# Issuing the loop's matmuls as halves of 256 columns in a gated attention kernel

**Trace summary.** The page is one execution under the profiler, slowest core; times in us unless marked ns, Lnnn a source line. Parts: engine busy times, 40 slices in busy tenths (PEclk is TensorE's granted clock), DMA queues, the critical chain, the costliest instruction groups (busy, mean ns, idle before and its releaser), DMA issues.

```text
span 233.3 us, 4212 instructions
## 1 busy us (share of the span) xinstructions
PE 226.8 (97%) x1189; PEld 187.1 (80%) x1189; DVE 211.2 (91%) x467; ACT 184.1 (79%) x422; POOL 166.3 (71%) x166
## 2 busy tenths in 40 slices
PE   7899999999999999999999999999999999999994
PEld 4667888888888888888888888888888888888892
DVE  4999799999989899898989989898998989899875
ACT  2697878979698797969878796997969699787961
POOL 3786458779595877959687696858869588844751
PEclk9999999999999999999999999999999999999999
DMA  7500000102100040100301012010401001001002
GB/s 213 180 0 1 3 1 0 45 4 79 56 16 29 0 135 0 45 0 0 135 0 45 0 53 81 0 45 0 135 0 45 0 0 45 0 4 45 32 16 90
DMA packets 5880, 9.21 MB, mean 39 GB/s; under 512 B 624, under 2 KB 2032, under 8 KB 5872
## 3 DMA queue, kind: packets, MB, share of 16 engines
q1 hardware_dynamic: 5440, 8.59, 10.9%
q10 hardware_dynamic: 432, 0.52, 0.6%
HBM read 4.92 MB, written 4.19 MB: 39 GB/s over the span
## 4 chain that ended last, share of the span: by engine, by line
PE 93%; DVE 3%; DMA 1%; ACT 1%; issue 0%; POOL 0%; DVEq 0%
PE front_ps L346 23%; PE score_ps L346 19%; PE ffn_ps L346 14%; PE probsT_ps L425 12%; PE gate_ps L346 10%; PE up_ps L346 9%; PE ffn_ps L478 3%; PE front_ps L356 3%; DMA x_all<-in_x 1%; DVE stats L1048 0%; DVE stats L1073 0%; DVE stats L924 0%; DVE sgT L1027 0%; PE probsT_ps L346 0%; POOL rstd L227 0%
## 5 line engine op out<-in xcount | busy, mean ns | idle before, releaser
L272 POOL TENSOR_TENSOR h_lo<-h,h_hi 128x512 fp32r<-128x512 f32 x47 | 60.2, 1295 | 41.6 <-ACT h_hi L715 41.6
L730 ACT ACTIVATE probs<-score_ps,neg_max 128x512 f32<-128x512 f32 x64 | 44.3, 703 | 2.3 <-DVE neg_max L962 2.3
L962 DVE TENSOR_REDUCE neg_max<-score_ps 128x1 f32<-128x512 f32 x64 | 43.3, 679 | 3.2 <-PE score_ps L346 3.2
L957 DVE TENSOR_TENSOR probsT_lo<-probsT_ps,probsT_hi 128x512 fp32r<-128x512 f32 x64 | 43.2, 679 | 0.4 <-ACT probsT_hi L735 0.4
L735 ACT ACTIVATE probsT_hi<-probsT_ps 128x512 fp32r<-128x512 f32 x64 | 38.4, 604 | 1.3 <-PE probsT_ps L425 1.3
L425 PE MATMUL probsT_ps<-ident,probs 128*128 128x128 f32 x256 | 37.6, 273 | 0.4 <-ACT probs L730 0.4
L741 ACT ACTIVATE tanh_g<-gate_ps 128x512 f32<-128x512 f32 x48 | 29.0, 605 | 10.1 <-PE up_ps L346 10.0
L425 PEld LDWEIGHTS probsT_ps<-ident,probs 128*128 128x128 f32 x256 | 31.1, 141 | 7.2 <-ACT probs L730 0.9
L968 DVE SCALAR_TENSOR_TENSOR act_g<-tanh_g,gate_ps 128x512 f32<-128x512 f32 x48 | 32.8, 683 | 2.5 <-ACT tanh_g L741 2.0
L725 ACT ACTIVATE scaled<-ffn_ps,recip 128x128 f32<-128x128 f32 x60 | 17.1, 371 | 20.9 <-PE ffn_ps L478 20.9
L975 DVE TENSOR_TENSOR h<-up_ps,act_g 128x512 f32<-128x512 f32 x48 | 32.8, 684 | 0.6
(11 more groups left out here) (125 smaller groups left out, 520.8 us busy)
## 6 DMA issues: line engine op xcount, KB each, us to landing
x_all<-in_x SPq DMA_DIRECT2D x15, 256.0 KB, 2.8
out_dram<-x_all SPq DMA_DIRECT2D x15, 256.0 KB, 2.0
out_dram<-x_all SPq DMA_DIRECT2D x2, 128.0 KB, 1.7
wg_i<-in_w_gate_t ACTq DMA_DIRECT2D x1, 192.0 KB, 3.2
wu_i<-in_w_up_t ACTq DMA_DIRECT2D x1, 192.0 KB, 4.0
wd_i<-in_w_down_t SPq DMA_DIRECT2D x1, 192.0 KB, 3.9
x_all<-in_x ACTq DMA_DIRECT2D x1, 128.0 KB, 3.0
x_all<-in_x SPq DMA_DIRECT2D x1, 128.0 KB, 2.8
```

Source lines behind the costliest of these rows:

```text
L272: nc.gpsimd.tensor_tensor(h_lo[p][j][:, :], h[j][:, :], h_hi[p][j][:, :].bitcast(F32), ALU.subtract).then_inc(h_lo_ready[j], 1)
L730: nc.scalar.activation(probs[i][:, :], score_ps[i % 2][:, :], ACT.Exp, bias=neg_max[p][:, i:i + 1], accum_out=row_sum[p][:, i:i + 1]).then ...
L957: nc.vector.tensor_tensor(probsT_lo[p][:, :, s], probsT_ps[i % 2][:, :].rearrange("p (k t) -> p k t", k=TILES), probsT_hi[p][:, :, s].bitc ...
L962: nc.vector.tensor_reduce(neg_max[p][:, i:i + 1], score_ps[i % 2][:, :], AX.X, ALU.max, negate=True).then_inc(max_done[i], 1)
```

**Timings so far.**

- time, median of 3 runs: 235.9 us (235.61 to 236.1)
- the profiled execution: 235.31 us, its span 233.3 us
- TensorE matmuls (PE): 226.8 us busy, 97%, 1189 matmuls
- TensorE weight loads (PEld): 187.1 us, 80%, 1189 loads
- VectorE (DVE): 211.2 us, 91%
- ScalarE (ACT): 184.1 us, 79%
- GpSimd (POOL): 166.3 us, 71%
- granted TensorE clock: 1.00
- chain of waits, by engine: PE 93%, DVE 3%, DMA 1%, ACT 1%
- matmuls of 512 columns: scores 192, gate and up 188, attention 180, down 90, q 45, VO 45

**Computes.**

```python
xn   = layernorm(x)
s    = softmax((xn @ QK) @ xn.T / sqrt(128)) @ xn @ VO
gate = xn @ wg.T;  up = xn @ wu.T              # hidden size 384
g    = silu((silu(gate) * up) @ wd.T)
x    = x + s * g
```

**Change tried.** All products of the loop except down's are issued in two halves of the columns, within the same bank: first all parts of columns 0 to 255, then all parts of columns 256 to 511. Attention keeps its four calls (k = 0 to 3) at their places; calls 0 and 1 now do the four blocks' sum for the first half of the columns, calls 2 and 3 for the second. The same functions serve the steps written out before and after the loop. No wait and no signal is changed.

```diff
+            def halved_product(ps, parts):
+                for s in halves:
+                    last = product(ps[:, s], [(lhsT, rhs[:, s]) for lhsT, rhs in parts])
+                return last
...
             def project_q(n, p):
...
-                product(front_ps[:, :], [(qk_hi[:, :], xT_hi[p][:, :]), (qk_hi[:, :], xT_lo[p][:, :]),
+                halved_product(front_ps[:, :], [(qk_hi[:, :], xT_hi[p][:, :]), (qk_hi[:, :], xT_lo[p][:, :]),
...
             def scores(b, p, i):
...
-                product(score_ps[i % 2][:, :], [(q_hi[p][:, s], xT_hi[p][:, :]), (q_hi[p][:, s], xT_lo[p][:, :]),
+                halved_product(score_ps[i % 2][:, :], [(q_hi[p][:, s], xT_hi[p][:, :]), (q_hi[p][:, s], xT_lo[p][:, :]),
...
-                product(gate_ps[:, :], [(wg[:, s], xT_hi[p][:, :]), (wg[:, s], xT_lo[p][:, :])])
-                product(up_ps[:, :], [(wu[:, s], xT_hi[p][:, :]), (wu[:, s], xT_lo[p][:, :])]).then_inc(gate_up_done[j], 1)
+                halved_product(gate_ps[:, :], [(wg[:, s], xT_hi[p][:, :]), (wg[:, s], xT_lo[p][:, :])])
+                halved_product(up_ps[:, :], [(wu[:, s], xT_hi[p][:, :]), (wu[:, s], xT_lo[p][:, :])]).then_inc(gate_up_done[j], 1)
...
             def attend(b, p, k):
...
-                last = product(front_ps[:, :], [(xv_hi[p][:, k, :], probsT_hi[p][:, k, :]),
-                                                (xv_hi[p][:, k, :], probsT_lo[p][:, k, :]),
-                                                (xv_lo[p][:, k, :], probsT_hi[p][:, k, :])],
-                               start=k == 0, stop=k == TILES - 1)
+                half, first = k // 2, k % 2 * 2
+                s = halves[half]
+                for t in (first, first + 1):
+                    last = product(front_ps[:, s], [(xv_hi[p][:, t, :], probsT_hi[p][:, t, s]),
+                                                    (xv_hi[p][:, t, :], probsT_lo[p][:, t, s]),
+                                                    (xv_lo[p][:, t, :], probsT_hi[p][:, t, s])],
+                                   start=t == 0, stop=t == TILES - 1)
...
             def project_vo(b):
...
-                product(ffn_ps[:, :], [(vo_hi[:, :], av_hi[:, :]), (vo_hi[:, :], av_lo[:, :]),
+                halved_product(ffn_ps[:, :], [(vo_hi[:, :], av_hi[:, :]), (vo_hi[:, :], av_lo[:, :]),
```

**Forecast.** TensorE was taken as the bound of the loop, priced by start-to-start distances. Attention's gain of 1.2 us against a loss of 3.1 us on the other 470 products gave 1.9 us more, 237.8 us, range 233.0 to 241.5.

**Outcome.** Change in run time: +1.3%.

The changed kernel takes 239.24 us (median of 4, 238.48 to 239.91), beside 235.75 us for the kernel before (median of 4, 235.12 to 236.1): a ratio of 1.013 with an interval of 1.0104 to 1.0156, so it is slower by about 3.5 us, 1.3%. The profiled executions are 237.2 us of span against 233.3.

What follows compares the result with a forecast made beforehand.

Steps and rivals of the forecast that it cites:

- The bound: In the loop TensorE sets the time, busy 97% of the span, its matmuls following each other without a gap.
- The term of the 470 products outside attention: Scores, gate and up, q and VO in halves lose about 6.7 ns each, 3.1 us, if scores and VO follow q and gate.
- The term of attention: Attention's 180 products in halves, at 113 ns a half as at the kernel's end, gain about 6.6 ns each, 1.2 us.
- The other side: All halves run at 113 ns, the 470 gain 3.3 ns each, saving 2.8 us in all, 233.1 us; chance of faster 0.28.

**Why the prediction was right, and where it failed.**

**The bound was right.** The prediction took TensorE as the bound of the loop and priced the change by the distance from start to start, whole against half. TensorE had no gap in a step before or after, and the step grew by 0.191 us (13.736 to 13.926), which made 2.7 us from the first scores to the end. Measured were 3.5 us (235.75 to 239.24 us, ratio 1.013, 1.0104 to 1.0156) against the 1.9 us predicted.

**Main cause.** A half of 256 columns took 117 to 120 ns in most of the loop, where half of a whole matmul takes 114 to 117 (228 to 235 ns for 512 columns), and 84 halves in a step pay for it. Most of the loss lies where the stationary tile (loaded as weights) and the moving tile (streamed past it) begin at the same distance behind a multiple of 256 bytes in SBUF, called equal offsets here. That is so in scores and VO: their halves took 119 to 120 ns, also with all other engines idle, and the two make 0.127 of the 0.191 us. In stretches of twelve halves that each read one pair of tiles, with the other engines idle, pairs with equal offsets took 118 to 120 ns and pairs with different ones 113 to 115, but for three pairs that showed both. When four unused gaps gave every stationary tile another offset than its moving tile, the same halved kernel took 235.22 us, 0.995 of the kernel before (0.9928 to 0.9972), with a step of 13.672 us. The number of matmuls and loads was the same, so the loss hangs on the tiles' places. That it is the offsets, and not another effect of the move, rests on the single pairs and on the gaps, whose effect had been forecast from those pairs (a step of 13.55 to 13.75 us); no run moved the tiles and kept the offsets equal.

The rest of the loss fell on products whose offsets differ (gate and up, attention, q), and went with what ran just before them, as told under attention.

**The floor under a half.** In a run of matmuls that each load weights, starts followed each other no faster than every 112 ns (35 matmuls of 128 columns, alone, in 3.91 us). With the columns cut at 384 in place of 256 and the same number of matmuls, a pair took 290 ns, a step 15.98 us and the kernel 271.4 us. By itself this floor cost the halves nothing: with the tiles moved a pair took 227 ns. That the tiles' places matter to a half because it runs so near to the floor is argued, not shown, and whole products felt the same gaps (238.16 us, ratio 1.0082).

The Trainium skill, "TensorE: Matmul & The Clock Gate", section "LDWEIGHTS (loading the stationary operand)", gives a weight load the number of its columns over 1.2 in ns, an estimate of 107 ns for 128 columns; the trace, with 112 ns from load to load, agrees nearly. The Trainium skill says in the section "Back-to-back issue gap" of the same page that the spacing is set by the weight load and the matmul together; the cut at column 384, with 290 ns a pair, agrees.

**The term of the 470 products outside attention** was predicted as 6.7 ns each, 3.1 us, from halves of q and gate ahead of the loop. Its size was about right in sum, 0.167 us a step or 2.7 us, but not in its parts: scores lost 0.113 us on 12 products, 9 ns each, and gate and up 0.031 on 12, 2.6 ns each. That one error made good the other is luck. With scores alone whole again the step came back by 0.100 us and the kernel took 237.26 us. Taking q and gate as the price of scores missed that scores read another pairing of tiles. The trace of the kernel before held a closer price: at its end, halves of VO, whose offsets are equal as those of scores are, start 120 ns apart (five distances in 0.60 us).

```profile
228.11 0.28 PE L346 MATMUL score_ps<-av_hi,vo_hi 128*128 128x256 f32 x1
...
228.71 0.28 PE L346 MATMUL score_ps<-av_hi,vo_lo 128*128 128x256 f32 x1
```

**The term of attention failed.** The step was the pace of 113 ns, taken from the end of the kernel into the loop: it predicted a gain of 1.2 us. In the loop attention's halves took 118 ns and it lost 0.028 us a step, 0.4 us. This miss of 1.6 us is more than all by which the loop's 2.7 us exceeded the 1.9 predicted.

What went with attention's pace was the pace just before. Its longest stretch, eighteen halves, comes behind gate and up. Behind halves of gate and up at 118 ns it kept 118 throughout, also with scores alone whole again. With attention alone in halves, so behind whole products, it reached 113 to 114 after four halves, and the step was 0.018 us shorter than before (236.11 us, ratio 0.9985, 0.9956 to 1.0013). With the tiles moved, which left attention's own offsets as they were, it went at 118 in the one step of twelve in which gate and up kept 118, and at 113 to 114 in the others; attention then took 2.736 us of a step instead of 2.800, a gain of 1.0 us over sixteen batches. So the price was right for a half at its best, but not behind these neighbours. Why a pace of 118 ns goes on from one product to the next is not explained by any run.

**The other side**, that all halves run at 113 ns and the kernel takes 233.1 us, was tied to how busy other engines are. That was the wrong condition: scores' halves took 120 ns with the others idle. With the tiles moved, nearly all halves came near 114 ns (q's stayed at 118) and the time fell by about 1.0 us below the kernel before, not 2.8: scores, gate and up, and q took as long as whole products had in the old places (0.001, 0.006 and 0.012 us of a step more), and only attention and VO gained.

**The start** was not in the prediction. In the two profiled executions the first scores came 1.2 us later after the change, behind a late load of wu. The kernel with whole products and moved tiles, whose program is no longer than before, started as late (11.01 us), and the one with halves and moved tiles at 10.23 us, so this is not shown to belong to the change.

**What to carry to other kernels.**

Before matmuls are made narrower, compare their columns' time with the pace of weight loads: at 128 columns a run of matmuls cost the loads (112 ns each), and at 256 a few ns that came with the tiles' places decided between loss and gain. Where TensorE is the bound, read start-to-start distances for each product in the stretch itself, for each pair of tiles and behind the same neighbours, since a pace measured in one place of the kernel need not hold in another. And where the tiles begin in SBUF is worth a run of its own: in the old places the halves were 3.5 us slower than whole products, with the four gaps they were 2.9 us faster (235.22 and 238.16 us).

**What was not expected of the hardware.**

Where stationary and moving tile begin changed the matmul's pace, and the same move went opposite ways for the two widths. In halves, with the other engines idle, equal offsets took 118 to 120 ns and most different ones 113 to 115. In whole matmuls, moving scores from equal to different offsets raised them from 230 to 233 ns, and the kernel went from 236.22 us (the kernel before on the same chip) to 238.16 us, ratio 1.0082. Gate and up, whose offsets differ in both, took the largest share of that (0.070 of 0.157 us a step), so equal or different does not account for whole matmuls. Only offsets of 32 and 224 bytes behind a multiple of 256 were tried, so which distance matters is open, and so is what in the chip it is.

The pace is not a matter of the two tiles alone. Halves of wg, vo and qk with xT, alone, took 113 to 114 ns behind a stretch at 113 and 118 behind one at 120. With the tiles moved, the same halves of scores went at 118 ns in one step of the loop, behind gate and up at 118, and at 113 in the others. It is no rule for all: in the changed kernel gate and up went at 113 ns right behind scores at 120.
